# Two heads per unit of shared-key attention, and an unrolled expert stage

### What is the reference?

```python
def _L1_attn_ref(x, Wq, bq, Wk, bk, Wv, bv, Wo, bo):   # x (1, 2048, 128), H=16, DK=64
    q = (x @ Wq + bq).reshape(B, S, H, DK)
    k = x @ Wk + bk
    v = x @ Wv + bv
    scores = jnp.einsum('bshd,btd->bhst', q, k) / np.sqrt(DK).astype(x.dtype)
    w = jax.nn.softmax(scores, axis=-1)
    out = jnp.einsum('bhst,btd->bshd', w, v).reshape(B, S, H * DV)
    return out @ Wo + bo
def _L1_ffn_ref(...):                                  # 8 experts, FF=512, top 2
    logits = xf @ router_w + router_b
    top_w, sel = jax.lax.top_k(logits, TOP_K)
    gates = jax.nn.softmax(top_w, axis=-1)
    def body(i, acc):
        h = jax.nn.gelu(xf @ w1[i] + b1[i], approximate=False)
        out_i = h @ w2[i] + b2[i]
        gate_i = jnp.sum(gates * (sel == i), axis=-1, keepdims=True)
        return acc + out_i * gate_i
```

### Which lines change?

In the attention a unit is two heads with 256 queries. For each key tile one head's values go to the lower half and the other's to the upper half, each over 256 columns. The sums of the exponentials are taken by a product with ones into the same halves, inverted as 128x256 elements, and multiplied into the values; one output product with both heads' weights follows, half a round later than before. In the expert stage the weights of two experts and all biases are loaded during the layer norm before. The loops are unrolled into 32 steps; router work is placed among the first steps, and gate transposes and bias products in steps 3 to 6. ScalarE makes the float16 half of the hidden activations by a copy, where it applied Gelu twice; VectorE makes the low half of x, where GpSimd did.

```diff
 # shared_attention_stage
-    UNITS = GROUPS * HEADS
+    PAIRS = HEADS // 2
+    HQ = QG // 2
+    UNITS = NT // HQ * PAIRS
     QW = QG * P
+    HEAD = (slice(0, HQ * P), slice(HQ * P, QW))
...
-                nc.tensor.matmul(ps[:, XB, :], wq[:, h].rearrange("p a e -> p (a e)"), xnT[:, g * QW:(g + 1) * QW],
-                                 start=True, stop=True).then_inc(q_made, 1)
+                for a in range(2):
+                    mm = nc.tensor.matmul(ps[:, XB, HEAD[a]], wq[:, 2 * pair + a].rearrange("p a e -> p (a e)"),
+                                          xnT[:, g * HQ * P:(g + 1) * HQ * P], start=True, stop=True)
+                mm.then_inc(q_made, 1)
...
                 for kt in range(4 * r, 4 * r + 4):
-                    a = kt % 2
-                    mm = nc.tensor.matmul(ps[a * HD:(a + 1) * HD, OB, :], V[:, kt, :], pT[kt % RING][:],
-                                          start=(kt < 2), stop=(kt >= NT - 2))
+                    for a in range(2):
+                        mm = nc.tensor.matmul(ps[a * HD:(a + 1) * HD, OB, HEAD[0]], V[:, kt, :], pT[kt % RING][:, HEAD[a]],
+                                              start=(kt == 0), stop=(kt == NT - 1))
...
-                for m in range(QG):
-                    mm = nc.tensor.transpose(ps[:, XB, m * P:(m + 1) * P], acc["dve"][u % 2][:, m * P:(m + 1) * P], const["ident"][:])
+                for a in range(2):
+                    mm = nc.tensor.matmul(ps[a * HD:(a + 1) * HD, XB, HEAD[0]], ones[:], acc["dve"][u % 2][:, HEAD[a]], start=True, stop=True)
                 mm.then_inc(den_ready, 1)
...
-                pe.wait_ge(o_out, u + 1)
-                pe.wait_ge(rden_ready, u + 1)
-                for m in range(QG):
-                    mm = nc.tensor.matmul(ps[:, XB, m * P:(m + 1) * P], oT[u % 2][:, m * P:(m + 1) * P], WoD[:, 1 + u % HEADS, :],
+                pe.wait_ge(o_scaled, u + 1)
+                for m in range(HQ):
+                    mm = nc.tensor.matmul(ps[:, XB, m * P:(m + 1) * P], oT[u % 2][:, m * P:(m + 1) * P], WoP[:, u % PAIRS, :],
                                           start=True, stop=True)
...
+                    if r == 3 and is_unit(u - 1):
+                        output(u - 1)
                     if r == 3 and is_unit(u + 1):
                         turn_maximum(u + 1)
...
-                    if r == 2 and is_unit(u - 1):
-                        output(u - 1)
...
-                nc.vector.tensor_reduce(den[:], ps[:, XB, :].rearrange("p (m n) -> p m n", n=P), AX_X, ALU.add).then_inc(den_summed, 1)
-                dve.wait_ge(den_summed, u + 1)
-                nc.vector.reciprocal(rden[:], den[:]).then_inc(rden_ready, 1)
...
+                nc.vector.reciprocal(rden[:], ps[:, XB, HEAD[0]]).then_inc(rden_ready, 1)
+                dve.wait_ge(rden_ready, u + 1)
+                dve.wait_ge(o_out, u + 1)
+                nc.vector.tensor_tensor(oT[u % 2][:], oT[u % 2][:], rden[:], ALU.mult).then_inc(o_scaled, 1)
...
+                nc.vector.tensor_tensor(rows, ps[:, XB, HEAD[0]].rearrange("p (t c) -> p t c", c=C), rows, ALU.add).then_inc(y_added, 1)
 # experts_stage: TensorE after
+            for t in range(NT):
+                mm = nc.tensor.matmul(ps[:, Y_BANK + 3, t * EXPERTS:(t + 1) * EXPERTS], xnT[:, t * P:(t + 1) * P], rw[:], start=True, stop=True)
+            mm.then_inc(l_ready, 1)
+            hidden(0)
+            for s in range(STEPS):
+                g = bias_group(s)
+                if g is not None and g < GROUPS - 1:
+                    turn_gates(g)
+                if s + 1 < STEPS:
+                    hidden(s + 1)
+                if g == GROUPS - 1:
+                    turn_gates(g)
+                if g is not None:
+                    biases(g)
+                output(s)
 # ScalarE after
+                act.wait_ge(h_ready, FCH * s + c + 1)
+                if s > 0:
+                    act.wait_ge(h_low, FCH * (s - 1) + c + 1)
+                nc.scalar.activation(hf[c][:], ps[:, HID_BANK + c, :], ACT.Gelu, bias=b1[:, s // GROUPS, c:c + 1], scale=1 / W_UNIT)\
+                    .then_inc(h_out, 1)
...
+                act.wait_ge(h_out, FCH * s + c + 1)
+                if s > 1:
+                    act.wait_ge(y_ready, s - 1)
+                nc.scalar.activation(h_h[s % 2][c][:], hf[c][:], ACT.Copy).then_inc(h_hi, 1)
 # ScalarE before
-                            nc.scalar.activation(hf[c][:], ps[:, c, :], ACT.Gelu, bias=b1[n][:, c:c + 1], scale=1 / W_UNIT)
-                            nc.scalar.activation(hh[g % 2][c][0][:], ps[:, c, :], ACT.Gelu, bias=b1[n][:, c:c + 1], scale=1 / W_UNIT)\
-                                .then_inc(h_out, 1)
 # VectorE after: low(0) stands between the maxima and the indices, low(1) behind the gap
+            for g in range(GROUPS):
+                cols = slice(g * HB, (g + 1) * HB)
+                dve.wait_ge(x_hi, g + 1)
+                nc.vector.tensor_tensor(x_l[:, cols], xnT[:, cols], x_h[:, cols], ALU.subtract).then_inc(x_split, 1)
...
+            add(0)
+            for s in range(1, STEPS):
+                if s + 1 < STEPS:
+                    low(s + 1)
+                if bias_group(s) is not None:
+                    add_biases(bias_group(s))
+                add(s)
 # build: the layer norm before takes the loads of rw, rb, b2, two w1, two w2 and eight b1
+                layernorm_stage(nc, ps, x, xn, xnT, ident, "ln3", loads=loads3)
+            experts_stage(nc, "moe", ps, x, xnT, const, ins, pre, out)
```

More of the change, by code:

```diff
@@ L1324, in shared_attention_stage @@
         acc = {who: [sb(f"acc_{who}{n}", [P, QW], F32) for n in range(2)] for who in ("pool", "dve")}
-        oT = [sb(f"oT{n}", [P, QW], F32) for n in range(2)]
+        oT = [sb(f"oT{n}", [P, HQ * P], F32) for n in range(2)]
+        ones = sb("ones", [P, HD], F32)
         negm = [sb(f"negm{n}", [P, QG], F32) for n in range(2)]
         m2 = [sb(f"m2{n}", [P, QG, 2], F16) for n in range(2)]
-        den, rden = sb("den", [P, QG], F32), sb("rden", [P, QG], F32)
-        den_summed = sem("den_summed")
+        rden = sb("rden", [P, HQ * P], F32)
         unit = sb("unit", [P, 1], F32)
@@ L1453, in high @@
                 act.wait_ge(q_made, u + 1)
-                nc.scalar.activation(q_hh[u % 4][:], ps[:, XB, :], ACT.Identity, bias=bq[:, u % HEADS, :]).then_inc(q_hi, 1)
+                for a in range(2):
+                    op = nc.scalar.activation(q_hh[u % 4][:, HEAD[a]], ps[:, XB, HEAD[a]], ACT.Identity, bias=bq[:, 2 * (u % PAIRS) + a, :])
+                op.then_inc(q_hi, 1)
             def maximum_row(u):
@@ L1514, in low @@
                 dve.wait_ge(q_hi, u + 1)
-                nc.vector.scalar_tensor_tensor(out=q_ml[u % 4][HD:P, :], in0=ps[HD:P, XB, :], scalar=bq[HD:P, u % HEADS, :],
-                                               in1=q_hh[u % 4][HD:P, :], op0=ALU.add, op1=ALU.subtract).then_inc(q_low, 1)
+                for a in range(2):
+                    op = nc.vector.scalar_tensor_tensor(out=q_ml[u % 4][HD:P, HEAD[a]], in0=ps[HD:P, XB, HEAD[a]],
+                                                        scalar=bq[HD:P, 2 * (u % PAIRS) + a, :],
+                                                        in1=q_hh[u % 4][HD:P, HEAD[a]], op0=ALU.add, op1=ALU.subtract)
+                op.then_inc(q_low, 1)
             def add(u, n):
@@ L1539, in invert, with output @@
                 dve.wait_ge(den_ready, u + 1)
-                wait(dve, y_added, u)
-                nc.vector.tensor_reduce(den[:], ps[:, XB, :].rearrange("p (m n) -> p m n", n=P), AX_X, ALU.add).then_inc(den_summed, 1)
-                dve.wait_ge(den_summed, u + 1)
-                nc.vector.reciprocal(rden[:], den[:]).then_inc(rden_ready, 1)
[L1545 to L1553, removed]
+                wait(dve, o_scaled, u)
+                nc.vector.reciprocal(rden[:], ps[:, XB, HEAD[0]]).then_inc(rden_ready, 1)
+                dve.wait_ge(rden_ready, u + 1)
+                dve.wait_ge(o_out, u + 1)
+                nc.vector.tensor_tensor(oT[u % 2][:], oT[u % 2][:], rden[:], ALU.mult).then_inc(o_scaled, 1)
+            def output(u):
+                rows = x[:, HQ * (u // PAIRS):HQ * (u // PAIRS) + HQ, :]
+                dve.wait_ge(y_ready, u + 1)
+                wait(dve, y_added, u)
+                nc.vector.tensor_tensor(rows, ps[:, XB, HEAD[0]].rearrange("p (t c) -> p t c", c=C), rows, ALU.add).then_inc(y_added, 1)
             dve.wait_ge(cleared, CLEARED)
@@ L1580, in _ @@
         def _(pool):
-            fillings = [(unit[:], 1 / M_UNIT)] + [(t[0:HD, :], 0.0) for t in q_ml]
+            fillings = [(unit[:], 1 / M_UNIT), (ones[:], 1.0)] + [(t[0:HD, :], 0.0) for t in q_ml]
             for n, (part, value) in enumerate(fillings):
@@ L1675, with experts_stage @@
 W_UNIT = 64.0
-def experts_stage(nc, stage, ps, x, xnT, const, ins, out):
+def experts_stage(nc, stage, ps, x, xnT, const, ins, pre, out):
     HB = QG * P
+    STEPS = EXPERTS * GROUPS
```

(233 more changed lines are left out.)

63 lines of the change are left out of this document (17 added, 46 removed).

### Where does the old version spend its time?

The page is one execution under the profiler, slowest core; times in us unless marked ns, Lnnn a source line. Parts: engine busy times, 40 slices in busy tenths (PEclk is TensorE's granted clock), DMA queues, the critical chain, the costliest instruction groups (busy, mean ns, idle before and its releaser), DMA issues. The chain is left out here.

```text
span 3164.4 us, 51853 instructions
## 1 busy us (share of the span) xinstructions
PE 2808.9 (89%) x18128; PEld 1337.9 (42%) x18128; DVE 2308.0 (73%) x3127; ACT 1769.3 (56%) x3622; POOL 2074.1 (66%) x1562
## 2 busy tenths in 40 slices
PE   3899889988998758778759999999999999999698
PEld 2445444544454325545523333333333333333466
DVE  4776677767776469579567777777777777777587
ACT  3556665666566358468325555555555555555487
POOL 4788888888888647357236666666666666666332
PEclk8999999999999889899869999999999999999799
DMA  4000000000000031011000000000000000000001
GB/s 88 1 1 1 1 1 1 1 1 1 1 1 1 1 72 32 25 33 31 22 0 1 1 1 1 1 1 1 1 1 1 1 1 1 1 1 1 21 20 27
DMA packets 45811, 31.55 MB, mean 10 GB/s; under 512 B 24654, under 2 KB 38528, under 8 KB 45568
## 3 DMA queue, kind: packets, MB, share of 16 engines
q1 hardware_dynamic: 45568, 28.43, 3.9%
HBM read 17.94 MB, written 1.05 MB: 6 GB/s over the span
## 5 line engine op out<-in xcount | busy, mean ns | idle before, releaser
L1595 POOL TENSOR_TENSOR at_acc_pool<-at_acc_pool,at_pT 128x512 f32<-128x512 f32 x576 | 770.4, 1338 | 382.8 <-ACT at_pT L1468 363.4
L1468 ACT ACTIVATE at_pT<-ps 128x512 f32<-128x512 f32 x1024 | 556.9, 596 | 448.3 <-PE ps L1386 448.3
L627 POOL TENSOR_TENSOR at_acc<-at_acc,at_pT 128x512 f32<-128x512 f32 (+3 forms) x512 | 626.0, 1223 | 140.9 <-ACT at_pT L400 84.1
L1500 DVE TENSOR_REDUCE at_negm<-ps 128x1 f32<-128x2048 f32 x256 | 586.6, 2292 | 139.0 <-PE ps L1367 135.0
L1395 PE MATMUL ps<-at_pT,V 128*64 128x512 f32 x2048 | 495.9, 605 | 0.7 <-ACT at_pT L1468 0.7
L400 ACT ACTIVATE at_pT<-ps 128x512 f32<-128x512 f32 (+3 forms) x640 | 308.1, 535 | 243.7 <-PE ps L241 172.6
L499 DVE TENSOR_REDUCE at_negm<-ps 128x1 f32<-128x128 f32 (+15 forms) x256 | 325.4, 1282 | 102.0 <-PE ps L276 101.9
L1385 PE MATMUL ps<-at_q_hh,k_hl 128*128 128x512 f16 x1024 | 392.3, 383 | 0.6 <-ACT at_pT L1468 0.6
L1386 PE MATMUL ps<-at_q_ml,k_uh 128*128 128x512 f16 x1024 | 389.1, 380 | 0.0
L259 PE MATMUL ps<-at_pT,at_V 128*64 128x512 f32 (+3 forms) x1280 | 282.2, 544 | 0.6 <-ACT at_pT L400 0.6
L274 PE MATMUL ps<-at_k_hh,at_q_hl 128*128 128x512 f16 (+3 forms) x640 | 161.1, 350 | 82.5 <-DVE at_negm L499 81.3
(11 more groups left out here) (251 smaller groups left out, 5664.4 us busy)
## 6 DMA issues: line engine op xcount, KB each, us to landing
loc_vs<-loc_v SPq DMA_DIRECT2D x64, 128.0 KB, 2.3
moe_w<-L_ffn_w SPq DMA_DIRECT2D x16, 256.0 KB, 3.0
loc_wqkv<-L_ffn_wqkv SPq DMA_DIRECT2D x3, 768.0 KB, 5.5
wo<-L_attn_wo SPq DMA_DIRECT2D x2, 512.0 KB, 9.2
wq<-L_attn_Wq SPq DMA_DIRECT2D x2, 512.0 KB, 5.4
WoD<-L_attn_Wo SPq DMA_DIRECT2D x2, 512.0 KB, 5.9
out<-x SPq DMA_DIRECT2D x4, 256.0 KB, 2.3
loc_h<-xf SPq DMA_DIRECT2D x8, 127.0 KB
```

The lines of the kernel that those rows point to most:

```text
L627: pool.tensor_tensor(mine[:, cols], first[:, cols], pT[(s + kt) % RING][:, cols], ALU.add).then_inc(added, 1)
L1468: nc.scalar.activation(pT[kt % RING][:], ps[:, ST + kt % 2, :], ACT.Exp).then_inc(probs_ready, 1)
L1500: nc.vector.tensor_reduce(negm[u % 2][:, m:m + 1], ps[:, MX:MX + 4, :].rearrange("p b n -> p (b n)"), AX_X, ALU.max, negate=True).then_inc ...
L1595: pool.tensor_tensor(mine[:], first[:], pT[b][:], ALU.add).then_inc(added["pool"], 1)
```

### What were the times without the change?

| what | before |
|---|---|
| profiled execution / span | 3166.17 / 3164.4 us |
| PE busy / DVE / ACT / POOL | 89% / 73% / 56% / 66% |
| attention, 1690 to 2930 us: PE busy, granted clock | 1237.3 of 1240 us, 1.00 |
| layer norm before the experts, 2930 to 2945.6 | PE 4.90 of 15.6 us, clock 0.56 |
| experts before the loop, 2945.6 to 2973.2 | PE 14.54 of 27.6 us, clock 0.56 |
| expert loop, 2973.2 to 3164.4 | PE 173.85, ACT 156.49, DVE 143.05 of 191.2 us, clock 0.99 |
| L1405 sum of exponentials, 4 transposes, then the next product | 2215.00, 2215.49 us |
| L1541 DVE sum, L1543 reciprocal 128x4, 128x16 in the router | 680, 178, 250 ns |
| L1772 gate transposes, L1777 bias products | 3.58, 4.02 us |
| ACT table load at a turn of the expert loop | 1283 ns |

### Faster or slower?

Run time went up by 0.64%.

The changed kernel takes 3189.44 us (median of four, 3184.31 to 3199.18) against 3173.57 us (3171.91 to 3176.34). The ratio is 1.0064, 95% interval 1.005 to 1.0079: slower by about 16 us, where 38 us less was forecast.

What follows compares the result with a forecast made beforehand. The prediction took TensorE to bound both the shared-key attention and the expert stage. 3174 us less 22 (attention) less 16 (experts) gave 3136 us, range 3110 to 3162; faster by over 0.2% had 0.87.

Steps and rivals of the forecast that it cites:

- VectorE's idle fifth of a unit: Shared-key attention: VectorE's reciprocal of 256 elements per partition, estimated at 1.7 us, fits in its idle fifth of a unit.
- The values in halves of 256 columns: Attention: sixteen value records of 256 columns should take the same 1.87 us as eight of 512.
- The danger that I named for a slower kernel: Attention: 32 additional value records cost 20 ns each, or loads don't hide: 41 us; with reciprocal wait near 3185; slower: 0.08.
- TensorE's saving a unit: Attention: TensorE's net time in a unit falls by 0.35 us, times 64: 22 us.
- The mis-sized term: Attention, output products: eight records take 0.99 us in a unit; four should take 0.5.
- The sum by ones: Attention: the sum over exponentials, 0.49 us as four transposes, becomes a product with ones in both halves, some 0.6.
- The experts: Expert stage: early first product, inserted work, router delay, shorter waits and layer-norm loads together net 16 us less.
- the 20 us: Expert stage: with weights loaded ahead, the first hidden product starts near 2952.7 instead of 2973.17, 20 us less.
- The fifteen loads: Layer norm before the experts: fifteen loads may hold it 2 us longer.
- TensorE's waits inside the steps: Expert stage: of TensorE's waits of 9.1 and 2.7 us, mostly at ScalarE's table reloads, some 8 goes when unrolled.
- the router: Expert stage: VectorE's router work, some 10 us, delays the first steps by about 4.
- the inserted work: Expert stage: gate transposes and bias products (3.58 and 4.02 us) return inside the steps, some 6 us.

### Why was the prediction wrong?

- **The main cause.** The changed attention puts a reciprocal of 128x256 elements (1.75 us) and a multiplication (0.42 us) on VectorE between the third and the fourth of the four maxima that it takes in a unit, and VectorE works in order. An addition behind them thereby starts beside one of GpSimd and takes 1.75 us in place of 0.68. The fourth maximum starts 1.5 us late, and TensorE, the engine that sets the time, idles for it: 55.9 us in 62 waits of 0.9 us. With that addition moved behind the fourth maximum, and nothing left out, the kernel took 3128.8 us in place of 3189.4. The 60.6 us agree with the unit, 20.88 against 19.91 us, times 62.
- **The step that failed** was that VectorE's idle fifth of a unit can hold the reciprocal. Its size was right (1.7 us estimated, 1.75 measured); its place, and what it pushes, were not looked at. The idle time before lay in pieces, and only 0.75 us of it lay between the third and the fourth maximum; behind that the result had about 1.0 us in hand (ready at 2202.53, used by TensorE at 2203.54). The change took from this margin as well, since the output product in that stretch now takes 0.64 us, not 0.99, and TensorE asks for the result so much sooner. Against this room VectorE's work between the starts of the two maxima grew from 3.69 to 6.01 us: 1.3 by the reciprocal and the multiplication, in place of a sum and a small reciprocal, and 1.0 by the longer addition. By these rows the first alone would have fitted, and the run with a shortened GpSimd shows it: the reciprocal kept its 1.75 us, and no wait was left. Both together did not fit.
- **What I did not see at all** was that the late addition would meet GpSimd. Before, it started at 2218.50, between two operations of GpSimd, and took 0.68 us; after, it starts 0.07 us behind one and takes 1.75, close to the rest of that operation (1.2 us) and its own 0.69. With all but the first of GpSimd's additions in a unit cut to a quarter of their columns it took 0.94 us and the kernel 3127.2 us. The Trainium skill, "SBUF — State Buffer", section "Who interferes with whom", states that a VectorE instruction with two inputs in SBUF contends with a GpSimd instruction that reads SBUF, and that issue order decides which one is blocked. The trace agrees: the addition, started 0.07 us behind GpSimd's, took 1.75 us, and the maximum over PSUM that followed beside GpSimd took 2.27, as elsewhere.
- **The reciprocal alone** is not the whole of it. With a copy in its place the kernel took 3138.5 us: 51 us less, with 10.8 us of waits left because in some units a 128x4 operation took 1.28 us behind GpSimd, in place of 0.17.
- **The values in halves of 256 columns** cost what was forecast, nothing: 1.88 us against 1.87 for four key tiles. The 0.43 us that was given for one record of 512 columns stands in no row; the nearest are two float32 records without a partner in the other half, 0.96 us together. The danger that I named for a slower kernel, 20 ns for each additional record, did not come about. The time that I gave for that side, near 3185, was near the measured one by luck: 41 of its us were for these records, and the wait on the reciprocal, the true cause, was only named with them.
- **TensorE's saving a unit** was 0.35 us in the sum and is 0.19 (20.10 to 19.91). The mis-sized term is the output product: half the records take 0.64 us, not 0.5 (2216.06 to 2216.70), against 0.99. The sum by ones takes 0.59 us as forecast. Without the wait the attention gains about 11 us, and not 22: from its first query product to the next layer norm it took 1297.9 us with the addition moved, and 1309.1 with the old attention and the new experts. Between these two kernels the medians differ by 17 us (3145.6 and 3128.8); in the two traces 4.7 us of the difference lie ahead of the attention, for a reason that stays open.
- **The experts** were forecast at 16 us less. With the expert stage alone changed the kernel took 3145.6 us, 25 less than 3170.6. In the traces the first hidden product starts 19.7 us after the layer norm's first statistics (2988.9 to 3008.65), before 40.7: the 20 us came as 21. The fifteen loads held the layer norm for nothing measurable (its stage 12.9 us, before 13.2) where I had put 2 us. TensorE's waits inside the steps fell from 11.8 to 4.1 us, 7.7 less, where I had 8 less and 4 more for the router. From the first hidden product to the end it went from 191.2 to 188.7 us, 2.5 less where 2 more was forecast: TensorE's busy time in it rose from 173.9 to 179.6 us, 5.8 for the inserted work (forecast as 6), and its idle time fell from 17.3 to 9.0. No run takes the parts of the expert stage one by one, so what the copy for the second Gelu, the unrolling and the early loads are worth each is read from the traces and not shown.

Together: 25 us gained by the experts, 11 by TensorE's shorter unit, and about 58 lost to the wait (the attention took 1356.2 us, and 1297.9 with the addition moved). 3173.6 less 36 and plus 58 is 3196, measured 3189.4. The 6 us that are left are no more than what single executions differ by ahead of the attention, where its first query product starts between 1621.6 and 1632.7 us in the six traces.

### What carries over to other kernels?

Idle time of an engine off the critical path is worth only what lies in the stretch where the new work goes: find the next result in that in-order queue that the bounding engine waits for, and sum the work ahead of it against its margin. Then look at what the other engine that can hold it is doing at the new moment, since an operation that shifts by 1 us may land behind another and double. If the new work must stay, put a neighbour with slack behind the critical result; here that one move was worth about 60 us.

### What was not expected of the hardware?

- A VectorE addition of two 128x512 tiles in SBUF takes 0.68 us or up to 1.75, and one of 128x4 elements 0.17 or 1.28, by whether a GpSimd addition (1.27 us) is running as it starts; reductions over PSUM stayed at 2.29 us.
- The reciprocal costs 1.75 us for 256 elements per partition, where a copy of the same 256 took 0.41 us.
- Weight loads of 64 columns hid behind float32 records of half the length, with twice as many of them: the time in which such loads run rose from 124.2 to 271.3 us in the attention's value products, their pace stayed at 1.88 us per four key tiles.
